# Set-up of a vision tower kernel: whole-tile loads, and phi's squares and norms moved

### What is the reference?

```python
def reference(x, cls_tok, tok_W, tok_b, tok_cls, pos, W_attn, b_attn, W_proj, b_proj,
              phi, ln_g, ln_b, w1, b1, w2, b2):
    Zp = einsum('bpd,ed->bpe', patchify(x), tok_W) + tok_b          # 196 patches of 768, 192 features
    h = concat([tok_cls, Zp]) + pos                                 # 197 tokens
    h = concat([cls_tok, h])                                        # 198 tokens
    q, k, v = split(layernorm(h) @ W_attn + b_attn)                 # 12 heads of 16
    h = h + softmax(causal(q @ k.T / 4)) @ v @ W_proj + b_proj
    y = layernorm(h)                                                # soft mixture of 64 experts x 16 slots
    phi_n = phi * rsqrt(sum(phi ** 2, axis=0) + 1e-6)
    logits = einsum('bmd,npd->bmnp', y, phi_n)
    D, C = softmax(logits, axis=1), softmax(logits over all slots)
    Xs = einsum('bmd,bmnp->bnpd', y, D)
    hdn = gelu((layernorm(Xs) * ln_g + ln_b) @ w1 + b1)
    return h + einsum('bsd,bms->bmd', hdn @ w2 + b2, C)
```

### What was edited?

Positions, token rows (with the patch bias), projection weights with their bias row and the output bias are laid out on the host as tiles of 112 rows, zeros behind the rows that are used; `W_proj` and the image come with their padding, so the memsets for these go. The order of the loads on the two queues is another. ScalarE squares phi ahead of its copy of the transposed first layer norm, and VectorE takes the sums ahead of the shuffles of q and k instead of behind them. For image 0 GpSimd takes one of the four differences of the keys instead of three. The embedding of image 1 precedes the first scores of image 0 instead of standing between its score blocks, and the counts of `keep_busy` differ. GpSimd waits for the output bias ahead of its first use of it.

```diff
...
 
         WT = early[0][:, 0:KC * EMB].rearrange("p (k e) -> p k e", k=KC)
 
-        wqk = sbp(phase_a, "wqk", [FC + 1, 2, GROUPS, 128])
-        wv = sbp(phase_a, "wv", [FC + 1, 2, EMB])
+        wqk = sbp(phase_a, "wqk", [LOADED, 2, GROUPS, 128])
+        wv = sbp(phase_a, "wv", [LOADED, 2, EMB])
         wproj = sbp(phase_a, "wproj", [128, GROUPS, EMB])
         phiT = sbp(phase_a, "phiT", [FC, 2, SJ, 128])
-        bproj = sbp(phase_a, "bproj", [TT, EMB])
-        posb = sbp(phase_a, "posb", [TT, 2, EMB])
+        bproj = sbp(phase_a, "bproj", [LOADED, EMB])
+        posb = sbp(phase_a, "posb", [LOADED, 2, EMB])
         rest_sign = sbp(phase_a, "rest_sign", [128, 1])
         phisum = sbp(phase_a, "phisum", [FC, 2, NPX])
         phirs = sbp(phase_a, "phirs", [FC, 2, NPX])
...
 
         phisq = E[0:FC, :, :].rearrange("p c (j q) -> p c j q", j=SJ)
         posadd = xn1[:, :, :]
-        pos_loads = [
-            (posb[1:TT, 0, :], pos_embed[0, 0:TT - 1, :]),
-            (posb[:, 1, :], pos_embed[0, TT - 1:TOK - 1, :]),
-            (posadd[0:1, 0, :], cls_tok[0]),
-            (posadd[1:2, 0, :], cls_token[0]),
-            (posadd[2:TT, 0, :], b.partition_broadcast(TT - 2)),
-            (posadd[:, 1, :], b.partition_broadcast(TT)),
-        ]
-
         def load_x(eng, i):
 
-            eng.dma_start(xT[i % 2][:, :, 2:TOK], xT_in[i]).then_inc(x_loaded[i % 2], 16)
+            eng.dma_start(xT[i % 2], xT_in[i]).then_inc(x_loaded[i % 2], 16)
 
         def load_w1(eng, p):
 
...
 
         def setup_sp(sp):
             load_x(sp, 0)
-            sp.dma_start(wqk[0:FC, :, :, :], Wqk_in).then_inc(wqk_loaded, 16)
-            sp.dma_start(wqk[FC:FC + 1, 0, :, :], bqk_in).then_inc(wqk_loaded, 16)
-            sp.dma_start(wv[0:FC, :, :], Wv_in).then_inc(wv_loaded, 16)
-            sp.dma_start(wv[FC:FC + 1, 0, :], bv_in).then_inc(wv_loaded, 16)
+            sp.dma_start(posb[:, :, :], pos_in).then_inc(pos_loaded, 16)
+            sp.dma_start(wqk[:, :, :, :], Wqk_in).then_inc(wqk_loaded, 16)
             sp.dma_start(phiT[:, :, :, :], phiT_in).then_inc(phi_loaded, 16)
-
-            sp.wait_ge(dve_set, 2)
-            for g in range(HG):
-                sp.dma_start(wproj[32 * g:32 * g + HS, :, :], W_proj.rearrange("(j g r) e -> g r j e", g=HG, r=HS)[g]
-                             ).then_inc(wproj_loaded, 16)
             load_x(sp, 1)
+            sp.dma_start(wproj[:, :, :], W_proj).then_inc(wproj_loaded, 16)
 
         def setup_act(act):
             act.dma_start(WT[:, :, :], WT_in).then_inc(WT_loaded, 16)
-            for dst, src in pos_loads:
-                act.dma_start(dst, src).then_inc(pos_loaded, 16)
-            act.dma_start(bproj[:, :], b_proj.partition_broadcast(TT)).then_inc(bproj_loaded, 16)
+            act.dma_start(posadd, tok_in).then_inc(pos_loaded, 16)
+            act.dma_start(wv[:, :, :], Wv_in).then_inc(wv_loaded, 16)
+            act.dma_start(bproj[:, :], b_proj).then_inc(bproj_loaded, 16)
             for dst, src in ((gT, gT_in), (bT, bT_in), (b1T, b1T_in)):
                 act.dma_start(dst[:, :, :], src).then_inc(cols_loaded, 16)
 
...
                                    pattern=[[-1, TT]], channel_multiplier=1).then_inc(mask_set, 1)
             pool.memset(k_high[:, :, :, :].bitcast(F32), 0.0).then_inc(keys_cleared, 1)
             pool.memset(k_rest[:, :, :, :].bitcast(F32), 0.0).then_inc(keys_cleared, 1)
-            pool.wait_ge(bproj_loaded, 16)
 
         def setup_phi_pool(pool):
 
...
                                minus_half[0:FC, :], ALU.pow).then_inc(phirs_ready, 1)
 
         def setup_dve(dve):
-            for u in range(2):
-                for k in range(KC):
-                    m = dve.memset(xT[u][:, k, 0:2], 0.0)
-            m.then_inc(dve_set, 1)
-
-            dve.memset(posb[0:1, 0, :], 0.0)
             dve.memset(vaug[:, :, :, :], 1.0)
-            dve.memset(wproj[:, :, :], 0.0)
-
             dve.memset(xn1T[FC:FC + 1, 0, :], 1.0)
             dve.memset(xn2_all[:, :, EMB:], 1.0).then_inc(dve_set, 1)
             dve.wait_ge(ident_set, 1)
...
             dve.wait_ge(parity_ready, 1)
 
             dve.tensor_scalar(rest_sign[:, :], parity[:, :], -2.0, 1.0, ALU.mult, ALU.add).then_inc(rest_sign_ready, 1)
-            dve.wait_ge(pos_loaded, 16 * len(pos_loads))
-            dve.tensor_tensor(posb[:, :, :], posb[:, :, :], posadd, ALU.add).then_inc(posb_ready, 1)
+            dve.wait_ge(pos_loaded, 32)
+            dve.tensor_tensor(posb[0:TT, :, :], posb[0:TT, :, :], posadd[0:TT, :, :], ALU.add).then_inc(posb_ready, 1)
+
+        def setup_norms_act(act):
+
+            act.wait_ge(phi_loaded, 16)
+            for c in range(2):
+                act.activation(phisq[:, c, :, :], phiT[:, c, :, :], ACT.Square).then_inc(phisq_ready, 1)
 
         def setup_norms_dve(dve):
 
-            dve.wait_ge(phi_loaded, 16)
-            for c in range(2):
-                dve.tensor_tensor(phisq[:, c, :, :], phiT[:, c, :, :], phiT[:, c, :, :],
-                                  ALU.mult).then_inc(phisq_ready, 1)
             dve.wait_ge(phisq_ready, 2)
             for c in range(2):
                 dve.tensor_reduce(phisum[:, c, :], phisq[:, c, :, :].rearrange("f j (p n) -> f p j n", p=NPX),
...
                 if t == 0:
                     if i == 0:
                         pe.wait_ge(WT_loaded, 16)
-                        pe.wait_ge(dve_set, 1)
+                    if i == 1:
+
+                        pe.wait_ge(h_ready, 1)
                     pe.wait_ge(x_loaded[i % 2], (i // 2 + 1) * 16)
 
                     wait_past(pe, h2_ready, i - 1)
...
 
                 if j == 0:
                     if i == 0:
-                        pe.wait_ge(wqk_loaded, 32)
+                        pe.wait_ge(wqk_loaded, 16)
 
                     pe.wait_ge(xn1T_copied, i + 1)
 
...
 
                     pe.wait_ge(q_split, i + 1)
                     pe.wait_ge(k_split, i + 1)
-                    pe.wait_ge(k_split_pool, (i + 1) * POOL_HEADS)
+                    pe.wait_ge(k_split_pool, pool_heads_through(i))
                 else:
 
                     pe.wait_ge(S_masked, (i * GROUPS + j) * 2)
...
             def proj(pe, i):
 
                 if i == 0:
-                    pe.wait_ge(wproj_loaded, 16 * HG)
+                    pe.wait_ge(wproj_loaded, 16)
                 pe.wait_ge(onT_ready, 2 * (i + 1))
                 for t in range(2):
                     for j in range(GROUPS):
...
             def v(act, i):
                 act.wait_ge(v_ready, i + 1)
                 if i == 0:
-                    act.wait_ge(dve_set, 2)
+                    act.wait_ge(dve_set, 1)
 
                 wait_past(act, O_ready, 2 * i)
                 act.activation(vaug[:, :, :, 0:HS],
...
                 if i == 0:
                     dve.wait_ge(keys_cleared, 2)
                 dve.wait_ge(qk_spread, i + 1)
-                for g in range(POOL_HEADS, HG):
+                for g in range(pool_heads(i), HG):
                     dve.wait_ge(k_high_ready, i * HG + g + 1)
                     sp_ = dve.tensor_tensor(head_keys(k_rest, g), qk_twice[32 * g:32 * (g + 1), 1, :, :],
                                             head_keys(k_high, g), ALU.subtract)
...
                 s_.then_inc(xn2_ready, 1)
 
 
-        POOL_HEADS = 3
+        def pool_heads(i):
+
+            return 1 if i == 0 else 3
+
+        def pool_heads_through(i):
+            return 1 + 3 * i
 
         def pool_k(pool, i):
 
             wait_past(pool, S_ready, i * GROUPS)
             pool.wait_ge(qk_spread, i + 1)
-            for g in range(POOL_HEADS):
+            for g in range(pool_heads(i)):
                 pool.wait_ge(k_high_ready, i * HG + g + 1)
                 pool.tensor_tensor(head_keys(k_rest, g), qk_twice[32 * g:32 * (g + 1), 1, :, :],
                                    head_keys(k_high, g), ALU.subtract).then_inc(k_split_pool, 1)
 
-                pool.wait_ge(k_split_pool, i * POOL_HEADS + g + 1)
+                pool.wait_ge(k_split_pool, pool_heads_through(i) - pool_heads(i) + g + 1)
 
         def pool_rstd(pool, i, mv, ve, rs, mv_ready, ve_ready, rs_ready, reader):
 
...
                     continue
 
                 if s == "e.turn1" and i == -1:
-                    keep_busy(pe, 7, 12)
+                    keep_busy(pe, 7, 15)
+                if s == "e.q0" and i == -1:
+                    keep_busy(pe, 7, 4)
 
                 if s == "a.s0" and i == 0:
-                    keep_busy(pe, 7, 14)
+
+                    pe_att.embed(pe, 1, 0)
+                    pe_att.embed(pe, 1, 1)
+                    keep_busy(pe, 7, 6)
                 if s == "a.p1" and i == 0:
                     keep_busy(pe, 7, 6)
                 if s == "a.p2" and i == 0:
                     keep_busy(pe, 7, 8)
                 if s in ("e.embed0", "e.embed1"):
-                    pe_att.embed(pe, i + 1, int(s[7]))
+                    if i != 0:
```

(71 more changed lines are left out.)

### What does the profiler show before the change?

One profiled execution on the slowest core, in us unless ns is written; L12 is line 12 of the kernel. 1 busy time (PEld: TensorE's weight loads), 2 busy tenths in 40 slices (PEclk: granted clock), 3 DMA queues, 4 the chain that ended last, 5 costly groups with the idle time before them and its releaser, 6 DMA issues.

```text
span 557.1 us, 9662 instructions; the slowest of 8 cores (545.8 to 557.1 us)
## 1 busy us (share of the span) xinstructions
PE 485.5 (87%) x3624; PEld 451.2 (81%) x3624; DVE 374.3 (67%) x871; ACT 246.4 (44%) x606; POOL 118.7 (21%) x112
## 2 busy tenths in 40 slices
PE   7077699999999999999969895998989799979997
PEld 7066688888988889888869785898979789878997
DVE  1157788989979899798995766854655676532131
ACT  0033548486484864848657443233223333325000
POOL 4035041423414334143241003220110110100000
PEclk9768989999999999999988997999989999989999
DMA  8501000140231402312025119999999999996011
GB/s 205 149 1 44 2 1 1 31 130 1 58 103 29 130 1 58 103 30 86 1 57 189 49 44 299 294 249 251 241 251 262 261 276 288 287 271 191 15 56 33
DMA packets 39226, 70.06 MB, mean 126 GB/s; under 512 B 3980, under 2 KB 29004, under 8 KB 39084
## 3 DMA queue, kind: packets, MB, share of 16 engines
q1 hardware_dynamic: 38060, 68.28, 45.0%
q10 hardware_dynamic: 1120, 1.17, 0.8%
HBM read 50.76 MB, written 6.08 MB: 102 GB/s over the span
## 4 chain that ended last, share of the span: by engine, by line
DMA 28%; PE 26%; DVE 25%; ACT 12%; issue 5%; SPq 1%; POOL 1%; ACTq 0%; DVEq 0%; POOLq 0%
DMA ein<-ys 21%; PE ps L1363 7%; ACT S L571 6%; DVE den L683 5%; PE ps L416 4%; DMA xn<-in_b 4%; DMA cys<-ys 3%; DVE tok_part L910 3%; PE ps L813 3%; ACT PT L580 3%; PE ps L477 2%; DVE ys L1331 2%; ACT LT L826 2%; PE ps L456 1%; DVE slot_max L879 1%
## 5 line engine op out<-in xcount | busy, mean ns | idle before, releaser
L1288 ACT ACTIVATE hid<-ps,b1T 128x128 f32<-128x128 f32 x192 | 53.1, 375 | 116.7 <-PE ps L1257 116.7
L571 ACT ACTIVATE S<-S,mn 99x99 f32<-99x99 f32 x192 | 61.9, 407 | 25.9 <-DVE mn L670 25.9
L1331 DVE COPY ys<-ps 128x384 f32<-128x384 f32 x32 | 17.8, 557 | 63.4 <-DMA ein<-ys 56.1
L755 PE MATMUL ps<-xn2T,phiT 96*128 96x198 f32 x256 | 48.8, 339 | 0.6 <-ACT xn2T L535 0.6
L813 PE MATMUL ps<-xn,E 99*128 99x193 f32 x256 | 46.9, 330 | 1.9 <-ACT E L847 1.2
L717 POOL TENSOR_TENSOR k_rest<-qk_twice,k_high 32x594 fp32r<-32x594 f32 x24 | 33.2, 1384 | 71.2 <-ACT k_high L550 69.9
L755 PEld LDWEIGHTS ps<-xn2T,phiT 96*128 96x128 f32 x256 | 44.0, 194 | 1.0 <-ACT xn2T L535 0.8
L813 PEld LDWEIGHTS ps<-xn,E 99*128 99x128 f32 x256 | 41.8, 190 | 3.2 <-ACT E L847 1.4
L1276 PE MATMUL ps<-ew,hid 128*128 128x192 f32 x216 | 42.1, 349 | 0.0
L1251 PE MATMUL ps<-ehT,ew 128*128 128x128 f32 x312 | 40.9, 282 | 0.0
L1251 PEld LDWEIGHTS ps<-ehT,ew 128*128 128x128 f32 x312 | 40.1, 200 | 0.3 <-issue 0.3
(11 more groups left out here) (132 smaller groups left out, 976.0 us busy)
## 6 DMA issues: line engine op xcount, KB each, us to landing
ew<-in_w SPq DMA_DIRECT2D x44, 576.0 KB, 11.2
early<-in_w SPq DMA_DIRECT2D x20, 576.0 KB, 11.6
ein<-xs SPq DMA_DIRECT2D x64, 96.0 KB, 2.2
ein<-ys SPq DMA_DIRECT2D x56, 96.0 KB, 7.5
combine_scratch<-Td SPq DMA_DIRECT2D x6, 792.0 KB, 3.7
CT_all<-combine_scratch SPq DMA_DIRECT2D x6, 792.0 KB, 11.1
early<-in_xT SPq DMA_DIRECT2D x8, 588.0 KB, 5.8
out<-h_all SPq DMA_DIRECT2D x8, 148.5 KB
```

What stands on the lines that cost most here:

```text
L571: p = act.activation(s, s, ACT.Exp, bias=mn[:, t, n:n + 1], scale=-1.0)
L755: mm = pe.matmul(ps[:, logits_bank(i, k), (j % 2) * TOK:(j % 2 + 1) * TOK], phiT[:, c, j, :], xn2T[:, c, :], start=(c == 0), stop=(c == 1))
L1288: g = act.activation(hid[p % 2][:, u, m, :], ps[:, hidden_bank(p, u), m * 128:(m + 1) * 128], ACT.Gelu, bias=b1T[:, m, 2 * p + u:2 * p + u ...
```

### How fast was the old version?

| | |
|---|---|
| time, median of 3 runs | 562.46 us (561.28 to 591.88) |
| profiled execution | 559.08 us |
| its span on the slowest core (the eight cores) | 557.1 us (545.8 to 557.1) |
| busy: TensorE, VectorE, ScalarE, GpSimd | 485.5, 374.3, 246.4, 118.7 us |
| chain that ended last, by engine | DMA 28%, PE 26%, DVE 25%, ACT 12% |
| DMA, GB/s in the first four of 40 slices | 205, 149, 1, 44 |
| DVE, busy tenths in the first four slices | 1, 1, 5, 7 |

### Did it help?

The edit saved 3.2% of the run time.

| | before | after |
|---|---|---|
| time, median | 562.64 us (561.28 to 591.88, 4 runs) | 544.87 us (542.64 to 546.86, 4 runs) |
| ratio | | 0.9683, 95% interval 0.9615 to 0.9751 |
| profiled execution, its span on the slowest core | 559.08, 557.1 us | 544.13, 542.3 us |
| spans of the eight cores, mean | 552.5 us | 539.0 us |
| busy: TensorE, VectorE, ScalarE, GpSimd | 485.5, 374.3, 246.4, 118.7 us | 490.6, 372.8, 248.6, 115.4 us |

The kernel is 14 to 22 us faster by the interval, 14.8 us by the spans of the slowest cores. The busy times hardly move: what went is waiting.

What follows compares the result with a forecast made beforehand. The first fifty microseconds were taken as bound by one chain, loads then VectorE work for image 0. Loads (likeliest 12 us), norms and keys (1.5) and embedding (0.7) gave about 14 us off: 548.3 us, range 543.5 to 553.5.

Steps and rivals of the forecast that it cites:

- the wait for the token bias: Start of image 0's chain: the bias load, rows spread over partitions, ends at 25.14 us; the chain waits 21.75 us.
- The term that was too small: Loads ahead of the first layer norm: whole tiles land at about 10 us, taking 11 to 13 us off the chain.
- The term that was too large: Work moved on image 0's chain: 1.5 us from squares, norm sums and key differences, 0.7 us from the second embedding.
- the norms and keys: Between shuffles and key split: phi's squares and sums, 2.26 + 2.35 us, leave; key differences return to VectorE; 1.5 us gained.
- The embedding's part: Between two score blocks: the embedding of 2.56 us leaves, mostly hidden by VectorE's softmax; 0.7 us gained.
- The other side: Before the first scores: late phi blocks ScalarE's copy, embedding holds scores; some 7 us lost, 555 us; within 2% had 0.25.

### Why was the prediction right, and where its terms were wrong?

The prediction said that the wait for the token bias is the largest piece, that some 14 us go in sum, and that the time comes to 548.3 us within 543.5 to 553.5. It came to 544.87. The mechanism was right. The sum was right to half a microsecond as far as the trace follows it: the first dispatch of image 0 (its first scaled row copy) starts 13.9 us earlier in the mean of the eight cores. Its terms were not right: the loads bring 2 us more than their term and the moves of work 2.5 us less, and that the two errors cancel is luck.

**The main cause.** The time fell because the sum of positions and token rows starts at 10.5 us instead of 25.9 (mean of eight cores), so that the first layer norm is released by the embedding, 11.8 us earlier, and the chain behind it starts that much sooner. With the loads alone changed (and the memsets that they replace gone), every other instruction in its old order, the first dispatch came 14.2 us earlier; with the whole change, 13.9.

**What in the loads.** The prediction named the load of the patch bias, whose rows are spread over partitions, and took whole tiles as the cure; it did not ask what made this load late. The bias goes out in two broadcasts, to 97 and to 99 rows, and the one of 97 rows was it. Cut into 96 rows and 1 row, with the same bytes and rows of the same size, it let the sum start at 17.2 us and gave 9.4 us at the first dispatch alone. And tiles of 101 rows instead of 112, else as in the change, let the sum start at 25.3 us and lost nearly everything again (first dispatch at 104.2 us beside 104.9 before). It is the row count that decides, not the tile: the 101 rows of the position tile go one after another on every core, over 18.0 us on core 0, the 112 rows up to 10 at a time within 3.7 us. The Trainium skill, page DMA: Bandwidth & Descriptors, section "Why a DMA increments its semaphore by 16 and not by 1", says that a transfer runs on the largest number of engines up to 16 that divides the slowest dimension of both its sides: 1 for 97 and for 101 rows, 16 for 96 and for 112. The landings agree in all four cases, and so do the packets of 4 B on ScalarE's queue: 16 more with the load cut in two, 15 fewer with a tile of 101 rows, as if each engine of a transfer ended its part with one. No record names the engine that moved a row, and no run varied the count of any other load. What the other loads' new form is worth lies between the cut and the loads alone: 95.5 against 90.7 us at the first dispatch, 4.8 us, of which 3.7 come from the earlier layer norm.

**The term that was too small.** The prediction gave the loads 11 to 13 us, the time by which the layer norm starts earlier. That was right, 12.3 us with the loads alone. It left out what the shorter wait does to TensorE. Before the change TensorE stood idle for 9 to 15 us ahead of the first transposes and then ran them and the projections at 0.50 of its clock, 4.30 us for twelve matmuls; without the wait they ran at 1.00 and took 2.26 us. The way from layer norm to scores shrank by 2.0 us with not one instruction of it changed.

**The term that was too large.** The moves of work were to bring 1.5 us for the norms and keys and 0.7 us for the embedding. On top of the loads they brought nothing (91.1 us against 90.7 at the first dispatch); in the kernel before, alone, 1.0 us, with a ratio of 0.9931 (0.9842 to 1.0019). The norms' part holds: with squares and sums put back on VectorE the first dispatch came 1.2 us later, 1.5 us counted from the layer norm. It is so small beside the 4.7 us of VectorE that went because ScalarE's four key copies end 3.7 us behind the shuffles in any case. The embedding's part has the wrong sign. VectorE's softmax did hide it, as the prediction said, but it had kept TensorE at work between the score blocks. Without it TensorE waits 1.55 us twice, the granted clock falls to 0.50 in the blocks and transposes behind, and the way from the first masked scores to the dispatch grows from 58.6 to 59.7 us. With the embedding put back that way was 58.5 us, the clock 1.00, and the first dispatch 0.7 us earlier than with the change. The way to the scores grew by 0.5 us there: TensorE then waits 3.4 to 3.8 us instead of 1.3 to 1.7 ahead of the first block, whose first matmul took 0.58 to 0.66 us instead of 0.43 on four of the cores.

**The other side.** The prediction's way to a time within 2% was that phi lands late, its squares hold ScalarE's copy of the transposed layer norm, and the next embedding holds the scores. The first happens on the three cores whose copy comes straight behind the squares (cores 0, 4 and 6): their way from layer norm to scores is 16.9 to 17.9 us, beside 16.1 on the other five. It costs them 0.8 to 1.8 us, and none of them is the slowest core. The second does not happen: the embedding ends 2.6 us or more ahead of the first score matmul on every core.

**Left open.** The runs give 17.8 us (14.0 to 21.7), the trace 13.9 at the first dispatch, 13.4 in the mean of the cores' spans and 14.8 between the slowest ones. From the first dispatch on both kernels take the same time in the mean (447.5 and 447.9 us). The step from 13.4 to 14.8 lies in how far the slowest core stands from the mean (4.6 us before, 3.3 after). The other 3 us lie in which executions were profiled: the one before took 3.6 us less than its median, the one after 0.7 us less. Why either differs from run to run is not known.

### What carries over to other kernels?

When a chain waits long for a small load, look at its row count before its size or its place: here the sum behind a load of 97 rows started at 25.9 us, and with 96 + 1 rows at 17.2 us; behind tiles padded to 112 rows it started at 10.5 us, and 101 rows were as bad as 97. A wait on an early chain costs a second time where TensorE idles in it, since here the matmuls behind it ran at half the clock; and work that seems free to move out of a gap may be what keeps that clock up.

### What did the hardware show unexpectedly?

A load of this kind also holds the engine that issues on the same queue: ScalarE's two broadcasts took 7.5 to 12.0 us to issue before on the eight cores (7.54 on core 0, where three took 1.42 us with the 97 rows cut in two), and with 101-row tiles the issue of the load of `wv` behind them took 5.5 to 7.1 us, beside 0.45 with 112 rows.

VectorE's combination for `qT` (128 x 594) took 1.76 us for images 0 and 1 before the change and 0.84 us for the others. It took 1.76 us where GpSimd ran its key differences beside it, and 0.84 us for image 0 of the changed kernel, where GpSimd ran the power of phi's norms at that time, 5.97 us long.
